# Pattern building and mask multiply moved from VectorE to GpSimd in a fused attention and quantized MLP layer

### What does this kernel compute?

```python
summary = (end_sum - prev_sum) / lengths           # mean of each 64-token window of layernorm(x)
q = x @ Wq + bq;  k = summary @ Wk + bk;  v = summary @ Wv + bv
allowed = ends[None, :] <= positions
scores = jnp.where(allowed, q @ k.T / 8, -jnp.inf) # 16 heads of 64
x = x + softmax(scores) @ v @ Wo + bo
h = gelu(block_quant(layernorm(x)) @ block_quant(w_fc).T + b_fc)
x = x + block_quant(h) @ block_quant(w_proj).T + b_proj
```

### Which lines change?

The building of the patterns (clearing, scaling, the copy of the mean) goes from VectorE to GpSimd, and VectorE's wait for the window's matmuls at the end is dropped. The mask multiply goes to GpSimd too. The mask isn't kept in SBUF any more: each tile's 128x128 mask is loaded from HBM repeated 16 times, into one of two halves of a new buffer. GpSimd waits for the exponentials of its own tile, where VectorE waited for all that had been entered. The matmuls that open and close the accumulation read a chunk of tokens instead of the mask as the operand that is multiplied with zeros. Three semaphores are new; the third chunk buffer gets one of its own.

```diff
-        dma("sync", "LD", mask_sb.ap().rearrange("p (t c) -> p t c", c=128),
-            mask_in.rearrange("(t p) c -> p t c", p=128))
...
         w("tensor", "LD", "VE")
-        S.op("tensor", lambda E: E.matmul(psA[:, 0:512], zeros_b[:], mask_sb[:, 0:512],
+        S.wait_at("tensor", "XS0", 16)
+        S.op("tensor", lambda E: E.matmul(psA[:, 0:512], zeros_b[:], xsq0[:, 0:512],
                                           start=True, stop=False))
...
-            xs_sem = ["XS0", "XS1", "GE"][ch % 3]
+            xs_sem = ["XS0", "XS1", "XS2"][ch % 3]
...
                 out=o, in_=o, func=ACT.Exp, scale=-0.5), inc="AE")
+            xs_ae[ch] = S.c("AE")
...
                 pt = patt0 if t % 2 == 0 else patt1
-                S.wait_at("vector", "PE", S.c("PE"))
-                S.op("vector", lambda E, p=pt: E.memset(p[:, :], 0.0), inc="VE")
-                S.wait_at("vector", "VE", S.c("VE"))
-                S.op("vector", lambda E, t_=t, n=ncols, p=pt: E.tensor_scalar(
+                S.wait_at("gpsimd", "PE", S.c("PE"))
+                S.op("gpsimd", lambda E, p=pt: E.memset(p[:, :], 0.0), inc="GE")
+                S.wait_at("gpsimd", "GE", S.c("GE"))
+                S.wait_at("gpsimd", "AE", xs_ae[ch])
+                S.op("gpsimd", lambda E, t_=t, n=ncols, p=pt: E.tensor_scalar(
                     out=p[:, 2 * t_:2 * t_ + n],
                     in0=base3[:, 0:n], scalar1=a_seq[:, t_:t_ + 1],
-                    scalar2=None, op0=ALU.mult), inc="VE")
-                S.op("vector", lambda E, t_=t: E.tensor_copy(
-                    out=meanb[:, :], in_=mv_seq[:, 2 * t_:2 * t_ + 1]), inc="VE")
-                S.wait_at("tensor", "VE", S.c("VE"))
+                    scalar2=None, op0=ALU.mult), inc="GE")
+                S.op("gpsimd", lambda E, t_=t: E.tensor_copy(
+                    out=meanb[:, :], in_=mv_seq[:, 2 * t_:2 * t_ + 1]), inc="GE")
+                S.wait_at("tensor", "GE", S.c("GE"))
...
                     start=False, stop=False), inc="PE")
-                S.wait_at("vector", "PE", S.c("PE"))
...
+        mexp = sb1("mexp", [128, 2 * 16 * 128], BF16)
...
         def p1_scores(s, u, epar):
             t = 4 * s + u
+            S.wait_at("sync", "GE", S.c("GE"))
+            msem = "MSK0" if u % 2 == 0 else "MSK1"
+            dma("sync", msem,
+                mexp.ap().rearrange("p (s_ g c) -> p s_ g c", s_=2, c=128)[:, u % 2, :, :],
+                mask_in.rearrange("(t p) c -> p t c", p=128)[:, t, :]
+                .unsqueeze(1).broadcast_to([128, 16, 128]))
+            msk_marks[t] = (msem, S.c(msem))
...
                 out=ebuf[:, o + 1024:o + 2048], in_=psB[:, :], func=ACT.Exp, scale=0.125), inc="AE")
+            exp_marks[t] = S.c("AE")
...
         def p1_softmax_av(s, u, epar):
             t = 4 * s + u
             eb = 2048 * epar
-            w("vector", "AE")
             e3 = ebuf.ap()[:, eb:eb + 2048].rearrange("p (g c) -> p g c", c=128)
-            msk = mask_sb.ap()[:, 128 * t:128 * t + 128].unsqueeze(1).broadcast_to([128, 16, 128])
-            S.op("vector", lambda E, e=e3, mk=msk: E.tensor_tensor(
-                out=e, in0=e, in1=mk, op=ALU.mult), inc="VE")
-            S.wait_at("vector", "VE", S.c("VE"))
+            m3 = mexp.ap().rearrange("p (s_ g c) -> p s_ g c", s_=2, c=128)[:, u % 2, :, :]
+            S.wait_at("gpsimd", "AE", exp_marks[t])
+            S.wait_at("gpsimd", msk_marks[t][0], msk_marks[t][1])
+            S.op("gpsimd", lambda E, e=e3, mk=m3: E.tensor_tensor(
+                out=e, in0=e, in1=mk, op=ALU.mult), inc="GE")
+            w("vector", "GE")
             S.op("vector", lambda E, e=e3: E.tensor_reduce(
                 out=ssum[:, :], in_=e, axis=AXX, op=ALU.add), inc="VE")
```

More of the change, by code:

```diff
@@ L103, in build_nc @@
         ones_row = sb("ones_row", [1, 128], BF16)
-        mask_sb = sb("mask_sb", [128, NT * 128], BF16)
         bqr = sb("bqr", [128, 8], F32)
@@ L166, in build_nc @@
         sem_names = ["LD", "LG", "ST0", "ST1", "PE", "VE", "AE", "GE", "XM",
-                     "XS0", "XS1", "WF0", "WF1", "X20", "X21", "XOW", "WBF"]
+                     "XS0", "XS1", "WF0", "WF1", "X20", "X21", "XOW", "WBF", "MSK0", "MSK1", "XS2"]
         sems = {n: es.enter_context(nc.semaphore("s" + n)) for n in sem_names}
@@ L287, in build_nc @@
         w("tensor", "LD", "VE")
-        S.op("tensor", lambda E: E.matmul(psA[:, 0:512], zeros_b[:], mask_sb[:, 0:512],
+        S.wait_at("tensor", "XS0", 16)
+        S.op("tensor", lambda E: E.matmul(psA[:, 0:512], zeros_b[:], xsq0[:, 0:512],
                                           start=True, stop=False))
-        S.op("tensor", lambda E: E.matmul(psA[:, 512:1024], zeros_b[:], mask_sb[:, 512:1024],
+        S.op("tensor", lambda E: E.matmul(psA[:, 512:1024], zeros_b[:], xsq0[:, 512:1024],
                                           start=True, stop=False))
@@ L443, in w_step @@
             return True
+        xs_ae = {}
         xs_view = xseq.rearrange("(c p) f -> p c f", p=128)
@@ L635, in build_nc @@
         st_count = 0
+        msk_marks = {}
+        exp_marks = {}
         def p1_loads_stats(s):
```

### What did one profiled run look like?

One profiled execution on the slowest core, in us unless ns is written; L12 is line 12 of the kernel. 1 busy time (PEld: TensorE's weight loads), 2 busy tenths in 40 slices (PEclk: granted clock), 3 DMA queues, 4 the chain that ended last, 5 costly groups with the idle time before them and its releaser, 6 DMA issues.

```text
span 2605.7 us, 17002 instructions; the slowest of 8 cores (2594.7 to 2605.8 us)
## 1 busy us (share of the span) xinstructions
PE 982.2 (38%) x5088; PEld 451.6 (17%) x5088; DVE 1005.6 (39%) x1798; ACT 516.8 (20%) x900; POOL 40.0 (2%) x60
## 2 busy tenths in 40 slices
PE   1111111111122332342342234555555555555556
PEld 0000000010011121121111112222222222222222
DVE  4555555666640031121221314344444444433332
ACT  1111111111120221211211302222222222222221
POOL 0000000000000000000000000000000000000000
PEclk9999999999998655655665566777777777777778
DMA  4232222232214202202113120000000000000000
GB/s 79 56 69 58 64 65 59 78 79 74 72 38 92 49 1 81 49 16 81 33 32 81 16 65 1 17 17 16 17 16 17 16 17 16 17 16 17 16 17 16
DMA packets 38393, 106.53 MB, mean 41 GB/s; under 512 B 5520, under 2 KB 5536, under 8 KB 36256
## 3 DMA queue, kind: packets, MB, share of 16 engines
q0 software_dynamic: 19392, 37.77, 8.9%
q1 hardware_dynamic: 18912, 67.68, 7.4%
HBM read 126.42 MB, written 16.78 MB: 55 GB/s over the span
## 4 chain that ended last, share of the span: by engine, by line
PE 33%; DVE 27%; issue 15%; ACT 14%; DMA 9%; DVEq 1%; SPq 0%; ACTq 0%; POOLq 0%
PE psC L999 10%; PE psE L239 4%; DVE wstr L392 3%; DVE qa_amax L974 3%; DMA wbuf<-wq_in 3%; PE psA L930 2%; PE psA L934 2%; ACT hqT L247 2%; DVE bnscr L465 2%; DMA wstr<-wfc_in 2%; PE psA L509 1%; DVE bnscr L467 1%; DVE ebuf L767 1%; DVE ssum L761 1%; DMA xmid_scr<-xmid_t 1%
## 5 line engine op out<-in xcount | busy, mean ns | idle before, releaser
L999 PE MATMUL psC<-wpjTq,hqT 128*128 128x512 bf16 x1024 | 259.2, 408 | 67.3 <-ACT hqT L247 67.3
L239 PE MATMUL psE<-ident,wqnat 128*128 128x128 bf16 x256 | 37.4, 300 | 339.1 <-DVE qa_e L345 314.4
L758 DVE TENSOR_TENSOR ebuf<-ebuf,mask_sb 128x2048 bf16<-128x2048 bf16 x16 | 19.6, 1226 | 345.3 <-ACT ebuf L749 319.3
L509 PE MATMUL psA<-xsq,patt 128*128 128x512 bf16 x64 | 37.4, 585 | 282.0 <-DVE meanb L506 282.0
L999 PEld LDWEIGHTS psC<-wpjTq,hqT 128*128 128x128 bf16 x1024 | 100.4, 103 | 202.8 <-issue 115.4
L218 DVE TENSOR_TENSOR hbuf<-hbuf,qa_eb 128x1024 f32<-128x1024 f32 x64 | 78.4, 1226 | 131.3 <-PE psD L239 128.5
L239 PE MATMUL psE<-ident,hqb 128*128 128x128 bf16 x256 | 27.9, 239 | 255.6 <-DVE hqb L221 255.6
L974 DVE TENSOR_REDUCE qa_amax<-hbuf 128x128 f32<-128x4096 f32 x16 | 70.7, 4420 | 83.2 <-ACT hbuf L951 83.2
L247 ACT ACTIVATE hqT<-psE 128x512 bf16<-128x512 f32 x64 | 38.2, 597 | 313.9 <-PE psE L239 313.9
L930 PE MATMUL psA<-wfcTq,xqfm 128*128 128x512 bf16 x256 | 98.6, 385 | 0.9 <-ACT xqfm L247 0.9
L934 PE MATMUL psA<-wfcTq,xqfm 128*128 128x512 bf16 x256 | 98.3, 384 | 0.0
(11 more groups left out here) (232 smaller groups left out, 1911.9 us busy)
## 6 DMA issues: line engine op xcount, KB each, us to landing
xsq<-xseq POOLq DMA_DIRECT2D x32, 512.0 KB, 6.4
wstr<-wfc_in SPq DMA_DIRECT2D x32, 512.0 KB, 4.5
wstr<-wpj_in SPq DMA_DIRECT2D x16, 1024.0 KB, 6.0
xring<-xown SPq DMA_DIRECT2D x16, 512.0 KB, 5.9
wbuf<-wq_in POOLq DMA_DIRECT2D x8, 1024.0 KB, 8.1
wbuf<-wo_in POOLq DMA_DIRECT2D x8, 1024.0 KB, 8.1
xmid_scr<-xmid_t SPq DMA_DIRECT2D x16, 512.0 KB, 2.6
x2r<-xmid_scr SPq DMA_DIRECT2D x16, 512.0 KB, 3.2
```

Source lines behind the costliest of these rows:

```text
L239: E.matmul(d, s, ident[:, :], start=True, stop=True),
L509: S.op("tensor", lambda E, b=buf, o=tt, p=pt: E.matmul(psA[:, 0:512], p[:, :], b[:, o * D:o * D + 512], start=False, stop=False))
L999: S.op("tensor", lambda E, c_=c, cc=cl, cjj=cj, s_=gs: E.matmul(psC[:, cc:cc + 512], hqT[:, 1024 * s_ + 128 * cjj:1024 * s_ + 128 * cjj + ...
```

### How long did it take before?

| | |
|---|---|
| median of 3 runs | 2609.61 us (2606.22 to 2610.05) |
| profiled execution | 2608.34 us, span 2605.7 us |
| TensorE busy | 982.2 us (38%) |
| VectorE busy | 1005.6 us (39%) |
| ScalarE busy | 516.8 us (20%) |
| GpSimd busy | 40.0 us (2%) |
| chain that ended last | PE 33%, DVE 27%, issue 15%, ACT 14%, DMA 9% |

### Did it help?

Change in run time: -7.3%.

The changed kernel takes 2418.47 us (median of 8 runs, 2417.4 to 2424.5) against 2608.89 us before: a ratio of 0.9272, 95% interval 0.9262 to 0.9282.

What follows compares the result with a forecast made beforehand. The prediction took VectorE's place in a chain of handovers, in prologue and attention, to bound the kernel. From 2609.6 us it subtracted 118 us for the prologue and 72 us for attention: 2420 us, range 2375 to 2500 us.

Steps and rivals of the forecast that it cites:

- The prologue: Windows of each weight chunk: moving patterns and matmul waits off VectorE saves 3.7 us per chunk, 32 times, 118 us.
- VectorE's place in a chain of handovers: Prologue and attention: this, not VectorE's busy time, was claimed to set the end of both stretches.
- Attention: Attention rounds 2 to 4 of each group: 6.0 us saved per round, 12 times, 72 us.
- GpSimd multiplies one round ahead: Attention: the multiply starts after its own tile's exponentials, hiding 6.6 us per round under the previous tile's matmuls.
- the same gain in every round: Attention: rounds 2 to 4 of each group were all counted at 6.0 us, from a round of 16.26 us.
- said to gain nothing: Attention: the first round of each group was given no gain.
- a wait of a few us for the repeated mask: Attention: expanded mask rows arrive by 256-byte pieces, so a few us of waiting was possible in some rounds.
- The way to a slower kernel: Prologue windows: dear small GpSimd operations make a pair 18 us, giving 2711 us; slower was given 0.07.

### Why was the prediction right?

The main cause of the outcome is that VectorE stopped waiting for work that its next step does not use. Narrowing those waits alone, with every operation left on VectorE and the mask left in SBUF, took the kernel from 2609.53 to 2428.92 us; the full change reached 2418.47 us. It frees VectorE of the same waits and moves two steps to GpSimd besides: by the differences between the kernels measured, moving the patterns gains some 36 us more and moving the multiply loses some 26 us.

**The prologue: right, and its size too.** The prediction held that each of 32 chunks loses about 3.7 us, because VectorE no longer builds two patterns and waits for their matmuls, and that GpSimd has 9 us to do it in: 118 us. With the patterns moved and the attention left as it was the kernel gained 120.7 us. On GpSimd the clearing takes 0.20 us, the scaling 0.31 us, the copy 0.19 us, and a chunk's pair of patterns with its matmuls 4.2 us, well inside the 9 us. In the whole change the stretch up to the first softmax shrank by 126.9 us, 3.1 of them at the start, which the prediction left out: the mask's transfer no longer lies ahead of the first weight tile.

**What the prologue's gain was made of.** The prediction held that VectorE's place in a chain of handovers sets the time, and not its busy time. With the patterns left on VectorE and only the waits narrowed the kernel gained 84.8 us, so waiting was some 70% of the prologue's gain; VectorE's own operations are the rest (120.7 - 84.8 = 36 us).

**Attention: the mechanism right, the size too large.** A group has four tiles, 0 to 3, and a round leads from one tile's transposes to the next one's. The prediction counted 6.0 us in each of the three rounds between them, 72 us in four groups, on the ground that GpSimd multiplies one round ahead. The trace has 61.1 us from the first softmax to the last: 65.2 us inside the groups, less 4.2 us by which the stretches between the groups were longer on the core shown. The cause of these 4.2 us is not shown; on five of the eight cores these stretches got shorter. The step that was mis-sized is the same gain in every round: in one group the three rounds gained 8.9, 4.4 and 3.5 us (16.25 to 7.36, 16.25 to 11.82, 13.03 to 9.55). Tile 1's exponentials are made together with tile 0's, so its softmax was wholly hidden. The exponentials of tiles 2 and 3 come only after the matmuls of the tile two before; from there GpSimd's 4.05 us, VectorE's 5.3 us and the handovers follow in a row and are only partly covered. The last round was also shorter before (13.03 us, having no next scores), which the prediction did not price. Tile 0 of each group, said to gain nothing, lost 0.7 us: from the start of its second exponential to its transposes it took 11.02 us before and 11.69 after. Its multiply began 3.2 us earlier (1.2 us after that start instead of 4.4) but took 2.8 us longer, and then VectorE's scaling lost 1.0 us beside GpSimd's next multiply.

**The move to GpSimd is not what gained in attention.** With the wait for the tile's own exponentials but the multiply left on VectorE the kernel gained 94.6 us; with multiply and wait changed together 68.1 us; with the multiply moved and the wide wait kept it lost 44.6 us. The multiply takes 4.05 us on GpSimd and 1.23 us on VectorE. The prediction estimated 4 us for it and charged it to the round, but it did not say that the move itself costs.

**The mask's transfers cost nothing seen.** The prediction held a wait of a few us for the repeated mask possible in some rounds. None showed: the 16 transfers landed 6.2 us after issue in the median, 10.2 us at most, and no GpSimd multiply was released by one; every idle stretch before the multiplies ended with an exponential.

**The way to a slower kernel did not come.** The prediction named 2711 us for the case that a pattern with its matmuls takes 9 us on GpSimd; it took 2.1 us.

**The total is closer than its terms.** The prologue gave 9 us more than was counted (126.9 against 118, 3.1 of them at the start) and attention 11 us less (61.1 against 72). They nearly cancel, so that 2420 us against the measured 2418.47 us is in part luck.

### What carries over to other kernels?

Before moving a step to an idle engine, look at what the step waits for: a wait for everything entered so far, where the step needs one earlier result, can cost more than the step itself, and narrowing it needs no other engine. A move pays where the step on the slower engine fits wholly in time that it has anyway (the patterns), and costs where it stays in the chain (the multiply). Test the wait and the move apart, since a change that makes both hides the sign of each.

### What did the runs show of the hardware?

When GpSimd's multiply and VectorE's scaling, both operations with two inputs in SBUF, ran at the same time, the one that started later lost most of the overlap and the other lost nothing. VectorE's scaling by the reciprocals (L779, 128x2048 bf16) takes 2.29 us alone. For tile 0 of each of the four groups it took 3.30 to 3.31 us: it starts at 784.62 while GpSimd's multiply of tile 1 runs until 785.78, an overlap of 1.16 us for 1.01 us lost, and that multiply keeps its 4.05 us. VectorE's reduction, with one input, lay wholly inside the same multiply and took its usual 2.29 us.

```profile
781.73 4.05 POOL L770 TENSOR_TENSOR ebuf<-ebuf,mexp 128x2048 bf16<-128x2048 bf16 x1
...
781.87 2.29 DVE L773 TENSOR_REDUCE ssum<-ebuf 128x16 f32<-128x2048 bf16 x1 [60.49 <-POOL ebuf L770]
...
784.62 3.30 DVE L779 TENSOR_TENSOR ebuf<-ebuf,srcp 128x2048 bf16<-128x2048 bf16 x1
```

For tile 3 it is the other way round: the scaling of tile 2 is running when GpSimd's multiply starts. The scaling keeps its 2.29 us, and the multiply takes 4.37 us, 0.32 us more for 0.46 us of overlap (806.64 to 807.10).

```profile
804.81 2.29 DVE L779 TENSOR_TENSOR ebuf<-ebuf,srcp 128x2048 bf16<-128x2048 bf16 x1
...
806.64 4.37 POOL L770 TENSOR_TENSOR ebuf<-ebuf,mexp 128x2048 bf16<-128x2048 bf16 x1 [4.68 <-ACT ebuf L759]
```

The lists by tile have the same extremes (min/median/max in ns), the changed kernel first:

```profile
L770 POOL TENSOR_TENSOR ebuf<-ebuf,mexp x16: 4040/4050/4371, 777.7 to 1304.5; 128x2048 bf16<-128x2048 bf16 x16
...
L779 DVE TENSOR_TENSOR ebuf<-ebuf,srcp x16: 2291/2293/3311, 784.6 to 1311.7; 128x2048 bf16<-128x2048 bf16 x16
```

In the kernel whose GpSimd multiply waits for all exponentials entered so far the two never overlap, and all 16 of each take the short time:

```profile
L779 DVE TENSOR_TENSOR ebuf<-ebuf,srcp x16: 2291/2291/2292, 912.4 to 1543.9; 128x2048 bf16<-128x2048 bf16 x16
```

```profile
L770 POOL TENSOR_TENSOR ebuf<-ebuf,mexp x16: 4039/4042/4046, 905.5 to 1537.0; 128x2048 bf16<-128x2048 bf16 x16
```

The Trainium skill, "GPSIMD Engine Reference", section Specifications, says that GpSimd's SBUF interfaces are shared with VectorE, with contention when VectorE's instruction has two SBUF inputs; L779 has two, and the trace agrees with 3.31 against 2.29 us. The same page, section "Elementwise — side-by-side cycle accounting", gives 4497 ns on GpSimd and 2293 ns on VectorE for an add of two tensors of 2048 fp32 elements, a ratio of 1.96. No run here has an fp32 add on GpSimd. For the mask multiply in bf16 the runs show 4.05 us and 1.23 us, a ratio of 3.3; VectorE's read one mask repeated by the access pattern, GpSimd's a full copy.
